# Attention's second product as seven block products, in rows 2 to 7 of a gated cross-attention and feed-forward kernel

## What was changed

With a 2 by 2 split of the transposed probabilities and of the context, the four output blocks are made from seven products of 128 by 128 and 128 by 512 in place of eight. The seven need three sums and differences of context blocks that GpSimd makes early, one more that it makes after the scores, and four sums of probability blocks on VectorE. Three products enter more than one output block: ScalarE copies the first, scaled, to SBUF, VectorE adds the third and the fourth to it, and GpSimd adds the shared parts into the row, VectorE the rest. The sums are kept in buffers that stand idle then (the transposed context and x, scaled z, q), so the loads of context and transposed context for the next row are issued after the last product. Means, centring, scores, maxima, probabilities and the products each move one pair forward, and the statistics of the first norm are both ahead of pair 0.

```diff
--- before.py
+++ after.py
@@ -83,6 +83,12 @@
         qrow = sb("qrow", [P, 2, DIM], bf16)
         probs = qrow[:, 1, :].bitcast(f32).rearrange("p (t c) -> p t c", t=TT)
         zmag = sb("zmag", [P, 2, DIM], bf16)
+
+        early = [zmag[:, 0, :].bitcast(f32), zmag[:, 1, :].bitcast(f32), qrow[:, 0, :].bitcast(f32)]
+        free = ctxT[:, :, :].rearrange("p (s a) n -> p s (a n)", s=4)
+        rights = early + [free[:, 0, :]]
+        lefts = free[:, 1, :].rearrange("p (s n) -> p s n", s=4)
+        parts = xT[:, :, :].rearrange("p (s a) n -> p s (a n)", s=4)
 
         mean_row0 = zmag[:, 0, 0:TT * 2 * P].bitcast(f32).rearrange("p (t n) -> p t n", t=TT)
 
@@ -149,6 +155,12 @@
         s_exp = sem("exp_done")
         s_prob = sem("probs_ready")
         s_att = sem("attended")
+        s_right = sem("context_sums_ready")
+        s_left = sem("prob_sums_ready")
+        s_prod = sem("block_products_done")
+        s_p1 = sem("first_product_copied")
+        s_part = sem("shared_parts_ready")
+        s_part_in = sem("shared_parts_added")
         s_x1 = sem("x1_ready")
         s_nm2 = sem("norm2_ready")
         s_zmag = sem("scaled_z_ready")
@@ -170,6 +182,7 @@
 
         NG = TT * HALVES
         NJ = 2 * TT
+        NP = 7
 
         def first(b):
             return isinstance(b, int) and b == 0
@@ -291,15 +304,13 @@
                         load_x(b + 2, t, s_x[t])
                 turn_h(b, 1)
                 turn_h(b, 2)
+                for p in range(3, 6):
+                    turn_h(b, p)
                 if b + 2 < BATCH:
-                    sp.wait_ge(s_score, TT * (b + 2))
+                    sp.wait_ge(s_prod, NP * b)
                     load_ctxt(b + 2, ctxT, s_ctxt)
-                turn_h(b, 3)
-                turn_h(b, 4)
-                if b + 2 < BATCH:
-                    sp.wait_ge(s_att, NG * (b + 2))
                     load_ctx(b + 2, ctx_sb, s_ctx)
-                for p in range(5, PAIRS):
+                for p in range(6, PAIRS):
                     turn_h(b, p)
                 if b + 1 < BATCH:
                     for j in range(NJ):
@@ -369,9 +380,49 @@
                 pool.dma_start(w_down[t * DTAIL:(t + 1) * DTAIL, KI - 1, :], down_tail).then_inc(s_wd[last_piece], 16)
             for t in range(TT):
                 inverse_root(3 * TT + t, t, 1)
-            with pool.Fori(2, BATCH) as a:
-                for n in range(2 * TT):
-                    inverse_root(2 * TT * a + n, n % TT, 0)
+
+            def context_sum(a, n, left, right):
+                pool.tensor_tensor(rights[n], left, right, ALU.subtract).then_inc(s_right, 1)
+
+            def early_sums(a):
+                pool.wait_ge(s_ctx, 16 * (a - 1))
+                pool.wait_ge(s_q, NJ * a)
+                if a == 2:
+                    pool.wait_ge(s_qx, NJ * a)
+                else:
+                    pool.wait_ge(s_qt[2], 16 * (a - 2))
+                context_sum(a, 0, ctx_sb[:, 0, 512:1024], ctx_sb[:, 0, 0:512])
+                pool.wait_ge(s_right, NG * (a - 2) + 1)
+                context_sum(a, 1, ctx_sb[:, 1, 512:1024], rights[0])
+                context_sum(a, 2, ctx_sb[:, 1, 512:1024], ctx_sb[:, 0, 512:1024])
+
+            def late_sum(a):
+                pool.wait_ge(s_score, TT * a + TT)
+                pool.wait_ge(s_right, NG * (a - 2) + 3)
+                context_sum(a, 3, ctx_sb[:, 1, 0:512], rights[1])
+
+            def add_parts(a, i):
+                for n, (p, t, h) in enumerate(((0, 0, 0), (1, 0, 1), (2, 1, 1), (2, 1, 0))):
+                    if p == 0:
+                        pool.wait_ge(s_p1, a - 1)
+                    elif n < 3:
+                        pool.wait_ge(s_part, 2 * (a - 2) + p)
+                    at = xs[i][:, t, h * 512:(h + 1) * 512]
+                    pool.tensor_tensor(at, at, parts[:, p, :], ALU.add).then_inc(s_part_in, 1)
+
+            for a in range(2, BATCH):
+                if a == 2:
+                    for t in range(TT):
+                        inverse_root(2 * TT * a + t, t, 0)
+                    early_sums(a)
+                else:
+                    early_sums(a)
+                    for t in range(TT):
+                        inverse_root(2 * TT * a + t, t, 0)
+                late_sum(a)
+                add_parts(a, a % NX)
+                for t in range(TT):
+                    inverse_root(2 * TT * a + TT + t, t, 0)
 
         @block.scalar
         def _(act):
@@ -450,7 +501,7 @@
                 n = (i + 1) % NX
                 for p in range(PAIRS):
                     if following:
-                        if p == 5 and not first(b):
+                        if p == 4 and not first(b):
                             exps(a, 0)
                             exps(a, 1)
                         if p == 8:
@@ -461,6 +512,10 @@
                         q_evac(b, 2)
                         q_evac(b, 3)
                     silu(b, p)
+                    if following and p == 5 and not first(b):
+                        act.wait_ge(s_prod, NP * (a - 2) + 1)
+                        act.activation(parts[:, 0, :], ps_down[0][:, :], ACT.Identity, bias=0.0,
+                                       scale=fac[:, 0:1]).then_inc(s_p1, 1)
                 if following:
                     make_both(a, 2, n)
                     make_both(a, 3, n)
@@ -568,14 +623,32 @@
                     if group(a) and g >= 1 and g < NG - 1:
                         q_transposes(0, g - 1)
 
-            def attend(a, g):
-                if g == 0:
+            def block_product(a, n):
+                if n == 0:
                     pe.wait_ge(s_prob, a - 1)
                     pe.wait_ge(s_ctx, 16 * a - 16)
-                if g >= 2:
-                    pe.wait_ge(s_x1, NG * a + g - 1)
-                for t in range(TT):
-                    attend_step(a, g, t)
+                if n == 2:
+                    pe.wait_ge(s_left, a - 1)
+                    pe.wait_ge(s_right, NG * a - 2 * NG + 2)
+                if n == 3:
+                    pe.wait_ge(s_right, NG * a - 2 * NG + 3)
+                if n == 4:
+                    pe.wait_ge(s_p1, a - 1)
+                if n == 5:
+                    pe.wait_ge(s_x1, NG * a + 1)
+                if n == 6:
+                    pe.wait_ge(s_part, 2 * a - 3)
+                    pe.wait_ge(s_right, NG * a - NG)
+                prob = [[probs_of(a)[:, t, c * P:(c + 1) * P] for c in range(TT)] for t in range(TT)]
+                bank, left, right = (
+                    (ps_down[0], prob[0][0], ctx_sb[:, 0, 0:512]),
+                    (ps_down[1], prob[1][0], ctx_sb[:, 1, 0:512]),
+                    (ps_misc[0], lefts[:, 1, :], rights[1]),
+                    (ps_misc[1], lefts[:, 2, :], rights[2]),
+                    (ps_down[0], lefts[:, 0, :], rights[0]),
+                    (ps_down[1], lefts[:, 3, :], ctx_sb[:, 1, 512:1024]),
+                    (ps_misc[0], prob[1][1], rights[3]))[n]
+                pe.matmul(bank[:, :], left, right, start=True, stop=True).then_inc(s_prod, 1)
 
             def q_transposes(a, j):
                 pe.wait_ge(s_q, NJ * a + j + 1)
@@ -733,18 +806,17 @@
                     if p >= 2 or not second(b):
                         wide_product(b, p, 0)
                     if following:
+                        if p == 2:
+                            transpose_means(a)
                         if p == 3:
-                            transpose_means(a)
-                        if p == 4:
                             scores(a)
+                        if p == 5:
+                            for n in range(4):
+                                block_product(a, n)
                         if p == 6:
-                            attend(a, 2)
-                            attend(a, 3)
+                            for n in range(4, NP):
+                                block_product(a, n)
                     wide_product(b, p, 1)
-                    if following:
-                        if p == 5:
-                            attend(a, 0)
-                            attend(a, 1)
 
                 if following:
                     pe.wait_ge(s_x1, NG * a + NG)
@@ -897,8 +969,34 @@
                 return dve.scalar_tensor_tensor(out=at, in0=attend_bank(a, g)[:, :], scalar=fac[:, 0:1], in1=at,
                                                 op0=ALU.mult, op1=ALU.add).then_inc(s_x1, 1)
 
+            def prob_sums(a):
+                prob = [[probs[:, t, c * P:(c + 1) * P] for c in range(TT)] for t in range(TT)]
+                dve.wait_ge(s_prob, a - 1)
+                n = mark(dve.tensor_tensor(lefts[:, 0, :], prob[0][1], prob[1][1], ALU.add))
+                dve.tensor_tensor(lefts[:, 2, :], prob[0][0], prob[0][1], ALU.subtract)
+                need(n)
+                n = mark(dve.tensor_tensor(lefts[:, 1, :], lefts[:, 0, :], prob[0][0], ALU.subtract))
+                need(n)
```

(54 more changed lines are left out.)

## The program it belongs to

```python
def reference(x, ctx, g_xattn, g_ffn, gate_w, up_w, down_w, scales...):
    # x, ctx: (8, 256, 1024) float32; gate_w, up_w: (2752, 1024); down_w: (1024, 2752)
    q = layernorm(x)
    sim = softmax(einsum('ncs,nds->ncd', ctx, q) * 256 ** -0.5, axis=1)
    x = x + tanh(g_xattn[0]) * einsum('ncd,nds->ncs', sim, ctx)
    z = layernorm(x)
    hidden = silu(fp8_linear(z, gate_w)) * fp8_linear(z, up_w)
    return x + tanh(g_ffn[0]) * fp8_linear(hidden, down_w)
    # fp8_linear rounds its input to float8_e4m3 and multiplies by weights that are float8 already
```

## Where the time went without the edit

| | |
|---|---|
| median of 3 runs | 583.95 us (583.02 to 584.16) |
| the profiled execution's time, its span | 583.05 us, 581.2 us |
| TensorE busy | 574.8 us (99%) |
| VectorE busy | 474.7 us (82%) |
| ScalarE busy | 172.3 us (30%) |
| GpSimd busy | 44.5 us (8%) |
| chain that ended last | PE 88%, DMA 8%, VectorE 2% |

### Profiler output for the unedited kernel

The page is one execution under the profiler, slowest core; times in us unless marked ns, Lnnn a source line. Parts: engine busy times, 40 slices in busy tenths (PEclk is TensorE's granted clock), DMA queues, the critical chain, the costliest instruction groups (busy, mean ns, idle before and its releaser), DMA issues.

```text
span 581.2 us, 8034 instructions
## 1 busy us (share of the span) xinstructions
PE 574.8 (99%) x2950; PEld 314.3 (54%) x2950; DVE 474.7 (82%) x1049; ACT 172.3 (30%) x213; POOL 44.5 (8%) x77
## 2 busy tenths in 40 slices
PE   9999999999999999999999999999999999999998
PEld 8658864464545545455454645446454464544454
DVE  6998996968978689696896879967899678986862
ACT  2273344231421333222430224312143131431110
POOL 3244100000001000010000100000000100000000
PEclk9999999999999999999999999999999999999999
DMA  7999999882165333743237333363323500151122
GB/s 306 274 214 213 213 213 241 299 183 92 36 126 188 92 91 49 168 142 91 90 69 182 99 91 99 61 180 111 102 85 76 165 19 18 36 124 56 37 43 74
DMA packets 81676, 73.40 MB, mean 126 GB/s; under 512 B 68080, under 2 KB 68336, under 8 KB 80752
## 3 DMA queue, kind: packets, MB, share of 16 engines
q1 hardware_dynamic: 76736, 56.02, 35.3%
q0 software_dynamic: 4912, 17.04, 14.6%
HBM read 65.54 MB, written 8.39 MB: 127 GB/s over the span
## 4 chain that ended last, share of the span: by engine, by line
PE 88%; DMA 8%; DVE 2%; POOL 1%; issue 1%; another core or an unknown queue 0%; POOLq 0%
PE ps_gate L632 21%; PE ps_up L632 21%; PE ps_down L644 11%; PE ps_misc L644 11%; PE ps_misc L520 10%; DMA w_down<-down_main 8%; PE ps_misc L552 7%; PE ps_gate L638 2%; PE ps_up L638 2%; DVE w_down L992 1%; PE ps_down L653 1%; POOL w_down L367 1%; PE ps_misc L481 1%; PE ps_gate L552 1%; PE ps_up L552 1%
## 5 line engine op out<-in xcount | busy, mean ns | idle before, releaser
L421 ACT ACTIVATE act_sb<-ps_gate,fac 128x512 f32<-128x512 f32 (+1 forms) x87 | 58.7, 677 | 267.8 <-DVE hmag L972 151.6
L632 PE MATMUL ps_gate<-w_gate,qT 128*128 128x512 bf16 x560 | 132.3, 379 | 0.0
L632 PE MATMUL ps_up<-w_up,qT 128*128 128x512 bf16 x560 | 132.1, 379 | 0.0
L644 PE MATMUL ps_down<-w_down,hq 128*128 128x512 bf16 x336 | 99.9, 379 | 0.9 <-DMA w_down<-down_main 0.5
L644 PE MATMUL ps_misc<-w_down,hq 128*128 128x512 bf16 x315 | 96.4, 379 | 0.0
L916 DVE SCALAR_TENSOR_TENSOR act_sb<-ps_up,fac,act_sb 128x512 f32<-128x512 f32 (+1 forms) x87 | 64.1, 737 | 36.3 <-PE ps_up L632 31.2
L632 PEld LDWEIGHTS ps_gate<-w_gate,qT 128*128 128x128 bf16 x560 | 54.6, 98 | 68.1 <-issue 3.4
L632 PEld LDWEIGHTS ps_up<-w_up,qT 128*128 128x128 bf16 x560 | 54.7, 98 | 66.4 <-issue 3.8
L955 DVE SCALAR_TENSOR_TENSOR act_sb<-hmag,act_sb 128x512 f32<-128x512 bf16 (+1 forms) x88 | 59.3, 674 | 0.9
L339 POOL TENSOR_TENSOR rstd<-veps,nhalf 128x1 f32<-128x1 f32 x32 | 24.4, 764 | 434.1 <-DVE veps L815 434.1
L644 PEld LDWEIGHTS ps_down<-w_down,hq 128*128 128x128 bf16 x336 | 32.6, 98 | 38.4 <-issue 1.8
(11 more groups left out here) (133 smaller groups left out, 505.1 us busy)
## 6 DMA issues: line engine op xcount, KB each, us to landing
x_row<-x SPq DMA_DIRECT2D x16, 512.0 KB, 4.2
out<-x_row SPq DMA_DIRECT2D x14, 512.0 KB, 7.1
xT<-x_t SPq DMA_DIRECT2D x6, 1024.0 KB, 6.9
ctxT<-ctx_t SPq DMA_DIRECT2D x12, 512.0 KB, 4.7
ctx_sb<-ctx SPq DMA_DIRECT2D x6, 1024.0 KB, 5.0
w_gate<-gate_main POOLq DMA_DIRECT2D x10, 512.0 KB, 21.2
w_up<-up_main POOLq DMA_DIRECT2D x10, 512.0 KB, 23.1
w_down<-down_main POOLq DMA_DIRECT2D x10, 512.0 KB, 40.8
```

Source lines behind the costliest of these rows:

```text
L421: act.activation(act_sb[:, p % 2, 0:n], ps_gate[p % 2][:, 0:n], ACT.Silu, scale=fac[:, 2:3]).then_inc(s_silu, 1)
L632: m = pe.matmul(bank[p % 2][:, :].rearrange("p (a n) -> p a n", a=2), qT[:, w, k, t * P:(t + 1) * P], wt[:, 2 * n:2 * n + 2, k, :], start= ...
L644: m = pe.matmul(down_bank(b, g)[:, :], hq[:, k, t * P:(t + 1) * P], w_down[:, k, h * 512:(h + 1) * 512], start=first_one, stop=last_one)
```

## Forecast, written ahead of the run

TensorE (99% busy) was taken to bound the kernel, VectorE (82%) close behind. Of 5.2 us at best, about 0.9 us of new wait for q a row eats the saving; likeliest about 0.2 us saved a row: 582.6 us, range 578.5 to 587.5.

## On the chip

Run time went up by 3.4%.

The changed kernel takes 603.69 us (602.19 to 606.42), the kernel before 583.79 us: ratio 1.0344, 95% interval 1.0326 to 1.0362. It is 19.9 us slower, outside the range given.

What follows compares the result with a forecast made beforehand.

Steps and rivals of the forecast that it cites:

- The saving: Float32 attention products on TensorE: seven of eight, 0.86 us less in each of six rows, 5.2 us at best.
- VectorE's lateness would cost almost nothing inside the pair loop: VectorE's ninth hidden pair and last clip of q about 2 us late, with the cost counted at the row's end.
- a short stall in the pair loop: Possible TensorE stall among a row's hidden pairs, said only to perhaps add to the new wait; no size given.
- GpSimd beside VectorE: Strongest way to slower: GpSimd's eight 512-column passes slow VectorE or hold its additions; row grows 0.7 us, 588 us; slower overall 0.33.
- The transposed q as the place where the saving goes: At TensorE's first up product: q's transfer lands late, about 2 us slack used up, about 0.9 us new wait eats saving.
- likeliest case: Whole kernel: about 0.2 us saved a row, 582.6 us, range 578.5 to 587.5; chance of faster 0.50.
- VectorE's added passes: On VectorE: three more 512-column evictions at about 0.67 us, four small probability sums at 0.2 us; some 2.9 us a row.

## Looking back

### Why the prediction was wrong

The kernel took 603.69 us where 582.6 us (578.5 to 587.5) was forecast, 19.9 us more than the kernel before.

**The saving: right.** The forecast said that one float32 product of 0.86 us fewer in each of six rows saves 5.2 us at best. The seven products take 0.86 us each and none of them waits.

**VectorE's lateness would cost almost nothing inside the pair loop: the step that failed.** The forecast added up VectorE's work, made it about 2 us late at its ninth hidden pair, and priced that at the row's end alone; a short stall in the pair loop "may add to it", at nothing in the sum. It never followed what VectorE's late result does to ScalarE. Attention moves one pair forward, but the diff puts the second norm's statistics behind hidden product 6, where they stood ahead of it, and its factors behind hidden pair 7, where they stood behind pair 6. So scaled z starts 47.2 us into the row, where it was 41.9 us. ScalarE takes its work in order, and the SiLU of pair 8 stands behind that scaled z. So hidden product 8 waits for its SiLU (1.82 us in the row looked at) and comes 5.70 us behind hidden product 7, where it was 2.73 us, and TensorE waits 2.08 us before the gate tail, in each of six rows: 12.5 us. This is the main cause. The Trainium skill, PSUM — Partial Sum Buffer, section Engine vs sequencer instructions, says that ScalarE's queue is strictly first in, first out, and the trace agrees: the SiLU, for which all was ready, started 3.1 us later, behind z. Two edits show it from two sides. With the norm of the first 128 rows computed ahead of hidden pair 7 in place of behind it, and nothing else changed, the kernel took 588.9 us, 14.8 us less. With the SiLU of pair 8 put ahead of that z instead, the same wait fell to 0.17 us and the time to 596.3 us. At its ninth hidden pair (pair 9, counted from 0) VectorE was in the end 4.2 us late, 53.2 us into the row in place of 48.9, and not 2 us.

**GpSimd beside VectorE: named as the risk, and mis-sized in the sum as zero.** A hidden subtraction that takes 0.68 us took 1.74 us while GpSimd added the shared parts (four passes of 1.24 us). Those 1.06 us are enough to make the wait of 0.95 us before gate pair 9, 5.7 us in all: with the additions cut to 16 columns it was gone and the kernel took 595.2 us. They are not its only source, since it was gone as well with VectorE's own added passes cut to 16 columns. The same holds for the three context sums: with the SiLU of pair 8 first and the additions cut, they stretched three passes of VectorE in row 1 by 0.93, 1.07 and 1.07 us. The Trainium skill, SBUF — State Buffer, section SBUF: two separate sides, describes a port pair that a GpSimd instruction and a VectorE instruction in a two-port mode, or with two SBUF inputs while GpSimd reads SBUF, hold in turn for a whole instruction, whichever starts first. The traces agree: in the row looked at passes with an input from PSUM kept their 0.74 us beside GpSimd, and the subtraction from SBUF alone did not. In row 1 of the changed kernel it was GpSimd's sum that grew, 2.16 us for 1.27, beside passes from SBUF of 0.68, 0.42 and 0.28 us that kept their length.

**TensorE's clock: not foreseen.** After the two waits (0.95 and 2.08 us) the granted clock fell to 0.50 (1.2 GHz) in three of the six rows, and the products behind them took 4.30 us in place of 2.65 us: 5.0 us. All four executions of the changed kernel had a mean clock of 0.991 to 0.994. With either wait taken away alone it did not fall in the profiled execution; but with GpSimd's additions cut, so that only the wait of 2.08 us was left, two of four executions had 0.994 and were the slower ones.

**The transposed q as the place where the saving goes: right as a mechanism, wrong as the place.** The forecast let the last clip of q use up a slack of 2 us and leave 0.9 us of wait, which cancels the 0.86 us saved (the 0.2 us a row of its likeliest case is in neither term). In the changed kernel there is no such wait, because the pair loop had already delayed the row's end: the last clip ends at 321.29 us, with the transfer's 3.1 us that makes 324.4, and the up product comes at 324.61, so 0.2 us of slack is left. The wait came up, at about 1.05 us in most rows, once the larger ones were taken away: with the SiLU of pair 8 first and GpSimd's additions cut to 16 columns the kernel still took 593.7 us. When the SiLU of pair 9 went first too, VectorE lost its wait of 1.15 us and q was in time: 582.0 us, 0.3% under the kernel before. That kernel leaves most of the shared parts out, so it tells where the time went and not what could be had. The fastest that does the whole work is the one with the norm moved, 588.9 us.

**VectorE's added passes: sized right, and not the main cause.** Against 2.9 us a row expected, its busy time grew by 4.8 us a row (503.3 against 474.7 us over six rows). Of that 1.1 us is the stretched subtraction and 0.8 us a short pass behind the maxima (460 ns on average where it was 160), so that 2.9 us is left for the passes themselves. With nearly all of their columns taken away the kernel still took 596.6 us, with the 2.08 us in all six rows.

What stays open: in row 1 of two runs, both with GpSimd's additions cut, TensorE waited 2.6 us for the centring of x; in both the context sums stretched three passes of VectorE by 3.0 to 3.1 us right ahead of it, which was not tried by itself. No kernel kept the eight products and moved only the attention, so what the move costs without the seven products isn't known. Why the clock fell in every second row is not shown. Times of the edited kernels spread by up to 6 us, so differences of 1 or 2 us between them carry nothing.

### What to carry to other kernels

When a step of a chain moves to another place in an engine's order, follow its result to every engine that takes it, and ask what stands behind it in that engine's queue; adding up the busiest engine's work does not show it. In a kernel whose main engine is 99% busy the slacks lie behind one another: the first wait hides the next, and a fix gives back less than its own wait until all are gone. Work given to an idle GpSimd isn't free where VectorE works from SBUF at the same time; passes that read PSUM were not held here, so beside them is the place to try (no run here moved it there).

### What was not expected of the hardware

- Two waits of TensorE, 0.95 and 2.08 us with 3.6 us of work between them, stood before each fall of the granted clock to 0.50, but the fall came only in every second row; in the profiles of edited kernels a wait of 1.53 us or of 2.08 us alone in a row was not followed by one, though some of their other executions had a mean clock of 0.994 to 0.997. With the SiLU of pair 8 first and GpSimd's additions cut a wait of 2.17 us for q was (the up product behind it took 2.88 us in place of 1.89 us); with the SiLU of pair 8 first alone the same wait was not.
- A pass of VectorE held by GpSimd shows as a longer pass (1.74 in place of 0.68 us) and not as idle time with a releaser, so that the profile's list of waits has no line for it; the mean of the group (752 ns against 669 ns) does.
- Even single-input passes of 16-bit data were held (1.49 us in place of 0.42 us), and GpSimd's own pass stretched in turn (1.60 us in place of 1.27 us).
